# The first microseconds of an attention and expert kernel: order of the first loads, mean of the query weights, split of the output weights

**Trace summary.** One profiled execution on the slowest core, in us unless ns is written; L12 is line 12 of the kernel. 1 busy time (PEld: TensorE's weight loads), 2 busy tenths in 40 slices (PEclk: granted clock), 3 DMA queues, 4 the chain that ended last, 5 costly groups with the idle time before them and its releaser, 6 DMA issues.

```text
span 1429.7 us, 28293 instructions
## 1 busy us (share of the span) xinstructions
PE 1375.3 (96%) x8114; PEld 1068.1 (75%) x8114; DVE 962.9 (67%) x2653; ACT 845.2 (59%) x1951; POOL 580.4 (41%) x718
## 2 busy tenths in 40 slices
PE   6798999999999999999899999999999999999997
PEld 4575777777777777777576777877778888888885
DVE  5888889889898898988776666666653433334342
ACT  2688979889798897988983222222213444434342
POOL 3342433424334243343154333333334555555553
PEclk9799999999999999999999999999999999999999
DMA  5545455465554645545366232222257779785652
GB/s 202 144 122 154 135 173 156 137 194 138 174 157 137 196 131 177 159 135 156 102 197 220 64 108 82 80 82 82 76 142 204 200 174 280 183 198 103 112 77 37
DMA packets 146069, 206.62 MB, mean 145 GB/s; under 512 B 35455, under 2 KB 73087, under 8 KB 145922
## 3 DMA queue, kind: packets, MB, share of 16 engines
q1 hardware_dynamic: 124850, 167.44, 38.5%
q0 software_dynamic: 17952, 33.64, 12.9%
q10 hardware_dynamic: 3120, 3.74, 0.8%
HBM read 105.49 MB, written 69.35 MB: 122 GB/s over the span
## 4 chain that ended last, share of the span: by engine, by line
PE 81%; DVE 5%; ACT 5%; issue 3%; POOL 2%; DMA 2%; SPq 1%; another core or an unknown queue 0%; DVEq 0%; POOLq 0%; ACTq 0%
PE psum L1480 13%; PE psum L1482 13%; PE psum L1481 12%; PE psum L687 12%; PE psum L802 7%; PE psum L781 6%; PE psum L732 3%; PE psum L733 3%; PE psum L734 3%; ACT a_probs L585 3%; PE psum L1547 2%; ACT a_probsT L591 2%; PE psum L702 1%; DVE a_probs L947 1%; PE psum L1576 1%
## 5 line engine op out<-in xcount | busy, mean ns | idle before, releaser
L585 ACT ACTIVATE a_probs<-a_probs,a_low 128x512 f32<-128x512 f32 x512 | 366.7, 717 | 84.5 <-DVE a_low L947 82.9
L947 DVE CUSTOM_DVE_ANT_0 a_probs<-psum,a_bias 128x512 f32<-128x512 f32 x512 | 345.5, 686 | 75.6 <-PE psum L781 72.2
L687 PE MATMUL psum<-a_ident,a_probs 128*128 128x128 f32 x2048 | 311.0, 275 | 8.0 <-ACT a_probsT L591 5.8
L687 PEld LDWEIGHTS psum<-a_ident,a_probs 128*128 128x128 f32 x2048 | 245.3, 141 | 77.3 <-issue 27.2
L781 PE MATMUL psum<-a_kT,a_q_stack 128*128 128x512 f32 x512 | 247.2, 484 | 10.2 <-DVE a_low L947 5.4
L591 ACT ACTIVATE a_probsT<-psum 128x512 f32<-128x512 f32 x328 | 190.7, 582 | 10.0 <-PE psum L687 9.8
L1349 POOL DMA_INDIRECT out<-b_y,b_pairs_sb x71 | 112.7, 1587 | 149.8 <-DMA out<-b_y,b_pairs_sb 84.5
L1781 DVE SCALAR_TENSOR_TENSOR b_v_hidden<-b_v_hidden,psum 128x256 f32<-128x256 f32 x71 | 29.9, 421 | 164.6 <-ACT b_v_hidden L1445 97.1
L953 DVE COPY a_probsT<-psum 128x512 f32<-128x512 f32 x184 | 126.0, 685 | 6.0 <-PE psum L687 4.1
L1480 PE MATMUL psum<-b_w,b_vT_hi 128*128 x284 | 117.3, 413 | 0.0
L802 PE MATMUL psum<-a_probsT,a_v 128*32 128x512 f32 x1024 | 116.7, 595 | 0.0
(11 more groups left out here) (217 smaller groups left out, 3059.1 us busy)
## 6 DMA issues: line engine op xcount, KB each, us to landing
b_w<-w_halves SPq DMA_DIRECT2D x16, 1536.0 KB
a_q_stack<-a_qT_hi SPq DMA_DIRECT2D x254, 64.0 KB, 2.0
a_q_stack<-a_qT_lo SPq DMA_DIRECT2D x253, 64.0 KB, 2.0
w_halves<-a_w_hi SPq DMA_DIRECT2D x96, 128.0 KB, 2.0
w_halves<-a_w_lo SPq DMA_DIRECT2D x96, 128.0 KB, 2.0
a_xT_in<-in_x_turned SPq DMA_DIRECT2D x32, 256.0 KB, 3.0
a_ctx_in<-in_ctx SPq DMA_DIRECT2D x32, 256.0 KB, 3.0
a_x_in<-in_x SPq DMA_DIRECT2D x32, 256.0 KB, 3.3
```

The lines of the kernel that those rows point to most:

```text
L585: nc.scalar.activation(probs[:, h % 2, t], probs[:, h % 2, t], ACT.Exp, bias=low[:, h % H, t:t + 1], scale=-1.0, accum_out=total[:, h // G ...
L687: last = nc.tensor.transpose(out[:, P * i:P * (i + 1)], src(i), identity[:])
L947: nc.vector.tensor_tensor_reduce(probs[:, h % 2, t], psum[:, t % 2], bias[:, t], 1.0, HUGE, ALU.add, ALU.min, low[:, h % H, t:t + 1]).then ...
```

**Old kernel.**

| what | value |
|---|---|
| median of 3 runs | 1428.33 us (1426.19 to 1428.5) |
| the profiled execution's own time | 1431.77 us |
| its span | 1429.7 us |
| TensorE busy | 1375.3 us, 96% |
| VectorE busy | 962.9 us, 67% |
| ScalarE busy | 845.2 us, 59% |
| GpSimd busy | 580.4 us, 41% |
| TensorE busy in us 0 to 8, 8 to 15, 15 to 21 | 0.00, 6.80, 3.62 us |
| VectorE busy in the same | 0.70, 0.78, 6.00 us |
| granted clock of TensorE in us 33 to 38, 38 to 50, 50 to 62 | 0.67, 0.50, 0.93 |

**Computes.**

```python
def _L0_xattn_ref(query, key, value, mask, wq, wk, wv, wo):
    Q = (query @ wq).reshape(B, L, H, DK).transpose(0, 2, 1, 3)      # query = layernorm(x)
    K = (key @ wk).reshape(B, L, KVH, DK).transpose(0, 2, 1, 3)      # key = value = ctx
    V = (value @ wv).reshape(B, L, KVH, DK).transpose(0, 2, 1, 3)
    ...
    scores = jnp.einsum('bhqd,bhkd->bhqk', rope(Q), rope(K)) / math.sqrt(DK)
    scores = jnp.where(mask == 0, -1000000000.0, scores)
    attn = jax.nn.softmax(scores, axis=-1)
    out = jnp.einsum('bhqk,bhkd->bhqd', attn, V)
    return out.transpose(0, 2, 1, 3).reshape(B, L, H * DK) @ wo

x = x + _L0_xattn_ref(_layernorm(x), ctx_1024, ctx_1024, mask, wq, wk, wv, wo)   # x: 8 x 512 x 512, 16 heads, 2 kv heads
x = x + _L0_ffn_ref(_layernorm(x), ...)                                          # 8 experts, 2 chosen, and a shared one
```

**Change tried.** The four pieces of wq are loaded ahead of all else, two from SyncE's queue and two from ScalarE's. Identity and selector (ident, pick) are loaded after them, the first turned x and the first context; the key and value weights follow on ScalarE's queue. VectorE adds the pieces of wq in two pairs, and TensorE takes the mean from the two sums. Centring and low parts take turns on VectorE, the low parts two pieces behind. TensorE waits for the identity after the mean. GpSimd's split of the output weights waits for the last sum of q and is made in four parts each of high and low.

```diff
--- before.py
+++ after.py
@@ -180,7 +180,7 @@
     RING = (2, 3, 4, TURN)
 
     names = "const_in kv_in ident_in wo_in mask_in wq_rounded wo_rounded wo_split weights_split consts_ready half_ready bias_ready "
-    names += "stats_ready aggregated moments_ready rstd_ready mean_filled wq_centred xT_rounded "
+    names += "stats_ready aggregated moments_ready rstd_ready wq_added mean_filled wq_centred xT_rounded "
     names += "xT_split q_filled q_rotated kv_filled kv_read kT_filled kT_ready "
     names += "qT_filled qT_rounded qT_split inverse_filled inverseT_ready spread_filled spread_ready wo_filled x2_ready "
     names += "q_added k_added k_rounded k_split k_ready "
@@ -387,13 +387,14 @@
 
         def body(part, b, par, more=True):
             if part == "start":
+                for c in range(2):
+                    sp.dma_start(probs[:, 0, c], wq[P * c:P * (c + 1)]).then_inc(wq_in[0], 16)
+                load_xT(b, 0)
+                load_ctx(b, 0)
                 for dst, src in ((ident, k["ident"]), (pick_raw, k["pick"])):
                     sp.dma_start(dst[:], src).then_inc(s["ident_in"], 16)
-                for c in range(DC):
-                    sp.dma_start(probs[:, 0, c], wq[P * c:P * (c + 1)]).then_inc(wq_in[c // 2], 16)
-                for t in range(2):
-                    load_xT(b, t)
-                    load_ctx(b, t)
+                load_xT(b, 1)
+                load_ctx(b, 1)
                 for t in range(2):
                     load_x_rows(b, t)
                 for t in range(2, TT):
@@ -494,9 +495,14 @@
         def split_wo(par):
             pool.wait_ge(s["wo_in"], 16)
             alone(pool, s["passed"])
-            nc.gpsimd.tensor_copy(wo_hi[:], q[:, 1 - par]).then_inc(s["wo_rounded"], 1)
+            pool.wait_ge(s["q_added"], TT)
+            for c in range(DC):
+                last = nc.gpsimd.tensor_copy(wo_hi[:, c], q[:, 1 - par, c])
+            last.then_inc(s["wo_rounded"], 1)
             pool.wait_ge(s["wo_rounded"], 1)
-            nc.gpsimd.tensor_tensor(wo_lo[:], q[:, 1 - par], wo_hi[:].bitcast(F32), ALU.subtract).then_inc(s["wo_split"], 1)
+            for c in range(DC):
+                last = nc.gpsimd.tensor_tensor(wo_lo[:, c], q[:, 1 - par, c], wo_hi[:, c].bitcast(F32), ALU.subtract)
+            last.then_inc(s["wo_split"], 1)
 
         def split_piece(b, n):
             pool.wait_ge(w_in[n % 2], b * (8 * PIECES) + 16 * (n // 2 + 1))
@@ -614,6 +620,8 @@
 
         def body(part, b, par):
             if part == "start":
+                for c in range(2, DC):
+                    act.dma_start(probs[:, 0, c], wq[P * c:P * (c + 1)]).then_inc(wq_in[1], 16)
                 act.dma_start(wkv[:, :, 0:KV], wk.rearrange("(c p) n -> p c n", p=P)).then_inc(s["kv_in"], 16)
                 act.dma_start(wkv[:, :, KV:2 * KV], wv.rearrange("(c p) n -> p c n", p=P)).then_inc(s["kv_in"], 16)
                 for dst, src in ((rope_k, k["rope_k"]), (rope_q, k["rope_q"])):
@@ -658,8 +666,6 @@
         bodies(act, body)
 
     def on_tensor(pe, following):
-        pe.wait_ge(s["ident_in"], 32)
-        pe.wait_ge(s["consts_ready"], 3)
 
         def wait_emptied(b, kind, i, back):
 
@@ -690,9 +696,9 @@
         def mean_of_weights():
 
             pe.wait_ge(s["half_ready"], 2)
-            for c in range(DC):
-                pe.wait_ge(wq_in[c // 2], 32)
-                last = nc.tensor.matmul(psum[:, 1], ones[:], probs[:, 0, c], start=(c == 0), stop=(c == DC - 1))
+            for r in range(2):
+                pe.wait_ge(s["wq_added"], r + 1)
+                last = nc.tensor.matmul(psum[:, 1], ones[:], probs[:, 1, r], start=(r == 0), stop=(r == 1))
             last.then_inc(s["mean_filled"], 1)
 
         def project_kv(part, b, t):
@@ -828,6 +834,8 @@
         def body(part, b, par):
             if part == "start":
                 mean_of_weights()
+                pe.wait_ge(s["ident_in"], 32)
+                pe.wait_ge(s["consts_ready"], 3)
                 pe.wait_ge(s["kv_in"], 32)
                 for t in range(TT):
                     project_kv(part, b, t)
@@ -1003,15 +1011,21 @@
 
         def body(part, b, par):
             if part == "start":
+                for r in range(2):
+                    dve.wait_ge(wq_in[r], 32)
+                    nc.vector.tensor_tensor(probs[:, 1, r], probs[:, 0, 2 * r], probs[:, 0, 2 * r + 1], ALU.add).then_inc(s["wq_added"], 1)
                 dve.wait_ge(s["ident_in"], 32)
                 nc.vector.tensor_copy(ident_r[:], ident[:]).then_inc(s["consts_ready"], 1)
                 nc.vector.tensor_copy(pick[:], pick_raw[:]).then_inc(s["consts_ready"], 1)
                 nc.vector.tensor_scalar(inverseT[:].rearrange("p (t n) -> p t n", t=TT), ident[:].unsqueeze(1).broadcast_to([P, TT, P]), 0.0, None, ALU.mult).then_inc(s["consts_ready"], 1)
                 x_low(part, b, 0)
                 dve.wait_ge(s["mean_filled"], 1)
-                for c in range(DC):
-                    nc.vector.tensor_tensor(probs[:, 0, c], probs[:, 0, c], psum[:, 1], ALU.subtract).then_inc(s["wq_centred"], 1)
-                for c in range(DC):
+                for c in range(DC + 2):
+                    if c < DC:
+                        nc.vector.tensor_tensor(probs[:, 0, c], probs[:, 0, c], psum[:, 1], ALU.subtract).then_inc(s["wq_centred"], 1)
+                    if c < 2:
+                        continue
+                    c -= 2
                     dve.wait_ge(s["wq_rounded"], c + 1)
                     nc.vector.tensor_tensor(wq_lo[:, c], probs[:, 0, c], wq_hi[:, c].bitcast(F32), ALU.subtract).then_inc(s["weights_split"], 1)
                 x_low(part, b, 1)
```

**Effect.** Change in run time: -0.23%.

The changed kernel takes 1424.98 us (median of 22 runs, 1422.82 to 1431.21), the kernel before, run beside it, 1428.57 us (22 runs, 1426.19 to 1432.76): 3.6 us less, ratio 0.9977 with a 95% interval of 0.9970 to 0.9984. The profiled execution of the changed kernel took 1424.75 us at a span of 1422.9 us. Its span is 6.8 us shorter than the one shown for before; that is more than the medians differ, because that execution of before (1431.77 us) was 3.2 us above the median of before. How much of it lay in the start is taken up in the last experiment.

What follows compares the result with a forecast made beforehand. One dependent chain, no full engine, was taken to bound the start; the first batch afterwards VectorE, then TensorE. The earlier mean (4.5 us) plus the sum of q (1.7) made 6.2 us, giving 1422.2 us; range 1419 to 1425.5.

Steps and rivals of the forecast that it cites:

- That a gain at the start reaches the end: Whole kernel: the full shift of the start, 6.2 us, should reach the end, giving 1422.2 us.
- Loads ahead: wq at 6.4 us, 1.7 us sooner: Kernel start: with query weights ahead on two queues, both pairs land by about 6.4 us, 1.7 us sooner.
- Two matmuls in place of four save 3.3 us, less 0.7 for a sum: Query weights' mean on TensorE: half of 6.69 us saved, 3.3 us, against one pair sum in series, 0.69 us.
- Centring follows the mean at once: VectorE at the start: everything behind hangs on the mean, there at 10.4 us, not 14.9: minus 4.5 us.
- the strongest way to a worse result: Start: late key/value weights, identity and turned x hold VectorE, split slows bias, clock slows TensorE: 1430 us; chance slower 0.03.
- The turned order of centring and low parts is worth nothing to VectorE: VectorE at the start: its eight operations stay, TensorE's first product moves but VectorE's end doesn't: 0.
- The sum of q: minus 1.7 us: VectorE's last sum of q: 2.37 us beside GpSimd's cast, about 0.69 with the split held back: minus 1.7 us.
- The split beside the bias costs 0 to 0.5 us: GpSimd's split runs until 6.7 us behind the sum of q, beside the bias (2.92 us): 0 to plus 0.5.
- The sum of 6.2 us: Start of the kernel: 4.5 us from the earlier mean plus 1.7 us from the last sum of q.
- The rival, that the start gains 5.3 us and the later kernel gives 1.7 back: Start against later kernel: the start's 5.3 us are real but partly paid back later; no chance given.

Runs made afterwards that it cites:

- the last experiment: The kernel before, unchanged, profiled a second time: 1429.34 us (8 runs), ratio to before 0.9999; the profiled execution took 1427.44 us.

**Why the prediction was right, and where its sum was too large.**

The forecast was 1422.2 us in a range of 1419 to 1425.5. The measured 1424.98 us lies 0.5 us inside the upper end, and the gain was 3.6 us (0.16 to 0.30%) where the sum had 6.2. The mechanism held in the main; the sum was too large by the part of the start.

**What made the kernel faster.** Two things of nearly the same size. The last sum of q on VectorE (0.69 us alone) had stood beside GpSimd's one large cast of the output weights and taken 2.35 to 2.37 us in both profiles of before; held back behind that sum, the split no longer blocks it. With only this put into the kernel before, the time fell by 1.6 us (1428.62 to 1427.02, ratio 0.9989, interval 0.9980 to 0.9998). With the whole change but this, the split left in one piece, it fell by 1.5 us (to 1427.11, ratio 0.9988, 0.9979 to 0.9997): that is the start's part, and the two make the 3.6 within the noise. In the start the centring of the query weights begins earlier, at 11.06 us in place of 13.20 in the second profile of before, because the weights land first (7.49 to 6.1 us) and the mean follows sooner. How this part divides between the loads and the sums of pairs, the times don't settle: with the mean taken from four pieces again it was 1425.12 us (six runs, an interval 3.6 us wide), with the loads in their old order 1425.93 us (ratio 0.9975, against 0.9977 of the changed kernel). By these medians the loads bring 1.9 us on top of the later split alone (1427.02 us) and the sums of pairs 1.1, each with the turned order of centring, and less on top of one another (0.95 and 0.1).

From the second profile of before to the changed kernel's, 2.14 us of centring and 1.66 of the sum of q, less 0.4 lost between them and 0.15 found behind them, make the 3.56 us by which the first score comes earlier. The 0.4 are an idle time of 0.38 us of VectorE ahead of the third product of q, which all four profiles of kernels with the sums of pairs have and none of the four without; what it waits for isn't known. The 0.15 are four transposes on TensorE that took 0.97 us in place of 1.12.

**Step by step.**

- *That a gain at the start reaches the end.* Held for the split: 1.66 us off the sum of q, 1.6 off the time. For the rest of the start it fits and isn't shown apart, as the length of that gain depends on the profiles compared (below).
- *Loads ahead: wq at 6.4 us, 1.7 us sooner.* The pieces were there at 6.1 us. Against the profile that the prediction used this is 2.0 us, against the second one 1.4.
- *Two matmuls in place of four save 3.3 us, less 0.7 for a sum.* This is the term that was mis-sized. The moment itself was met: the mean was forecast for 10.4 us and came at 10.69. What was off is what it was taken from, 14.89 us. Each of these full-precision matmuls is two passes in the trace, and the 6.69 us of that profile were the long case: in the second profile of the same kernel the same eight passes took 5.55 us. TensorE begins with passes of 0.85 us and later makes them at 0.43; the four passes of the changed kernel are all of the slow kind (3.75 us with a wait for the second sum), and those that were saved would largely have been fast, if the kernel starts as in the second profile; in the first, all eight were slow. From landing to mean it is 13.20 - 7.49 = 5.7 us in the second profile of before, 10.69 - 6.1 = 4.6 in the changed kernel: 1.1 us in place of 2.6. Of that the start of centring keeps 0.7 us against a mean from four, and the first score nothing (37.75 with four, 37.78 with pairs, one profile each): 0.38 us go in the idle time told above, 0.3 in the transposes (0.66 us with four, 0.97 with pairs).
- *Centring follows the mean at once.* Missed in the sum, though the prediction named it as the strongest way to a worse result. The identity and the selector, now behind other loads, landed at 9.82 us, and the VectorE work that needs them, in order ahead of centring, held it to 11.06 us, 0.37 behind the mean. The same start had the selector at 10.9 us in another execution and centring at 12.14. With the two loads moved forward centring came at 10.72 us, but the first score at 38.02: a wait for rows of x (0.30 us) took most of it back, four transposes of 1.12 us in place of 0.97 some more, and the time, 1424.47 us, can't be told from 1424.98.
- *The turned order of centring and low parts is worth nothing to VectorE.* Held by the chain: from the start of centring to the end of the last low part 4.89 us before (14.91 to 19.80) and 4.88 after (11.06 to 15.94).
- *The sum of q: minus 1.7 us.* Held, 1.66 to 1.68 us, and shown alone by the kernel with nothing but the later split, 1.6 us in the time.
- *The split beside the bias costs 0 to 0.5 us.* It cost nothing in the changed kernel's profile: the bias took 1.22 us, not 2.92, as it began 0.03 us ahead of GpSimd's first low part. That order is luck of a few hundredths: in the kernels with the loads in their old order and with the identity moved forward it began 0.1 us behind a low part and took 2.25 and 2.24 us, which still ended ahead of the first score. With the split in one piece, beside the changed start, the bias took 4.91 us and held the first row minimum back to 41.58 us, at a time of 1427.11 us. Cut in parts it was held by one part only. The split ran longer than forecast, until 8.4 us behind the sum of q and not 6.7 (32.62 to 41.04 us).

The sum of 6.2 us was that of an execution of before that had begun late. Its start, 1.7 us behind the second profile's (first score at 43.05 and 41.34 us), was read as the rule. Between these two profiles and the changed one the first score lies 5.27 or 3.56 us earlier, and only the second agrees with the medians. That the typical run of before begins like the second profile is argued from this agreement and not shown, and the closeness of 3.56 to 3.6 is partly luck. A third execution of the same start, in the kernel with nothing but the later split, began centring at 14.28 us, between 13.20 and 14.91; and the changed start, seen again with the split in one piece, began it at 12.14 us and not at 11.06. By pairs of these the centring gains 1.1 to 3.9 us. The averages, 14.13 and 11.60 us, give 2.5, an estimate from five executions, where the prediction's sum had 4.5.

The rival, that the start gains 5.3 us and the later kernel gives 1.7 back, is out for the split, whose gain reached the end whole. For the rest it is neither supported nor excluded: from the first score to the end of the span it is 1384.06 us in the second profile of before, 1386.69 in the first and 1385.15 in the changed kernel, and up to 1390.3 in the other profiles, so one and the same stretch varies by more than the effect.

**What stays open.** The changed kernel's runs reach up to 1431.21 us, and they fall in two groups: 14 of 22 at 1422.8 to 1425.2 us, eight at 1426.9 and above, none between. In the kernel with the identity forward the profiled execution took 1428.90 us, 4.4 us above its median; from around 764 us, where attention hands over to the experts, it runs 4.4 us later against the changed kernel's profile than just before. Busy time by windows, of that kernel and then of the changed one, and VectorE's row in the first of them:

```profile
760.00:775.00 15.00, 10.10 (x43) 6.76 (x43) 7.12 (x18) 2.87 (x6) 2.83 (x5) 0.89 0.61 225
```

```profile
760.00:775.00 15.00, 13.13 (x67) 9.93 (x67) 7.80 (x31) 5.67 (x8) 4.82 (x6) 1.00 0.73 273
```

```profile
764.46 0.69 DVE L989 TENSOR_TENSOR a_x_res<-psum,a_x_res 128x512 f32<-128x512 f32 x1 [2.68 <-DMA a_x_res<-in_x]
```

TensorE stood still for 4.9 of 15 us (1.9 in the other), and the granted clock of this stretch is 0.89 (1.00 in the other). It waited for VectorE's sum with the residual, and that sum for rows of x whose load was issued at 758.6 us, where the changed kernel's profile has 753.75. The kernel with the mean from four pieces shows the same in its profiled execution of 1429.87 us (2.38 us of waiting for the same load); the other six profiles don't. Whether this makes the upper group of times, and how often either kernel has it, isn't known; it is far from the change.

**What to carry to other kernels.**

A stretch of a few microseconds at a kernel's start has to be seen in more than one execution before its length goes into a sum: here it differed by 1.7 us with the same instructions, as much as the terms themselves. The first matmuls ran at half pace here, so the passes that a shorter computation saves at the start can be the later, faster ones: two of four matmuls gone brought the start of centring 0.7 us and not half of 6.7. A large GpSimd operation on data that isn't urgent belongs behind VectorE's last urgent operation and in parts, so that what it meets waits for a part; and constants that an in-order engine touches ahead of the critical data have to be loaded ahead of it too (here that moved the critical step by 0.34 us and the time by nothing that could be measured).

**What the runs showed of the hardware.**

**VectorE and GpSimd block each other whole.** Three bias computations of one shape show it: 1.22 us where it began first, 2.92 us where GpSimd's low part still ran for 1.84 us (40.28 to 42.12), 4.91 us where it ran for 3.82 more (36.45 to 40.27). The two that came second ended 1.1 us behind GpSimd. A sum of two SBUF tiles, 0.69 us alone, took 2.36 beside a cast of 1.90, and the other way round the cast took 2.39. The Trainium skill, page "SBUF — State Buffer", section "Who interferes with whom", says that VectorE in a two-port mode and GpSimd lock each other out for a whole instruction, the first to issue winning, and that a VectorE instruction with two inputs in SBUF contends with a GpSimd instruction that reads it. The traces agree with both.

**TensorE's first passes, and what the granted clock column shows.** In the windows of the first profile of before, 8 to 16 us:

```profile
8.00:10.00 2.00, 1.80 (x2) 0.84 (x3) 0.00 (x0) 0.00 (x0) 0.00 (x0) 1.00 1.04 402
12.00:14.00 2.00, 2.00 (x3) 0.76 (x3) 0.00 (x0) 0.00 (x0) 0.00 (x0) 1.00 0.06 22
14.00:16.00 2.00, 1.77 (x10) 1.05 (x8) 1.09 (x2) 0.36 (x1) 0.00 (x0) 1.00 0.00 0
```

The column (the third number from the right) says 1.00 throughout, and yet a pass takes 0.85 us up to 14.3 us, half the pace of the 0.43 us seen later in the other profiles. The two paces stand in the ratio of the levels, 1.2 and 2.4 GHz, so for the start of a span the length of the passes has to be read, not the column. The trace's first record of the granted clock, at the full level, stands at 14.25 us in this execution; ahead of it the column has nothing to go by. The pace changes where that record stands: at 11.39 us in the second execution of the same kernel (its passes change between 11.2 and 11.7), at 13.21 in the third execution of this start, and at 10.05 in the kernel with the weights ahead and four pieces (at about 10.2). Centring began at 14.91, 13.20 and 14.28 us in the first three: in these the late start goes with the late clock. The Trainium skill, page "TensorE: Matmul & The Clock Gate", section "What's actually happening", says that the number of a kernel's first matmuls at the lower clock differs from run to run of the same kernel; the two profiles agree.
